# Four layers of cross attention on one core: weighted sums in blocks of three chunks, and mask rows ahead of the wait for the left queries

### Which function is being tuned?

```python
def mha(q, k, v):
    B, Sq, _ = q.shape
    Skv = k.shape[1]
    qh = q.reshape(B, Sq, N_HEADS, D_HEAD).transpose(0, 2, 1, 3)
    kh = k.reshape(B, Skv, N_HEADS, D_HEAD).transpose(0, 2, 1, 3)
    vh = v.reshape(B, Skv, N_HEADS, D_HEAD).transpose(0, 2, 1, 3)
    scores = jnp.einsum('bhqd,bhkd->bhqk', qh, kh) / math.sqrt(D_HEAD)
    attn = jax.nn.softmax(scores, axis=-1)
    out = jnp.einsum('bhqk,bhkd->bhqd', attn, vh)
    return out.transpose(0, 2, 1, 3).reshape(B, Sq, D_EMBED)
```

### Which lines change?

Weighted sums are issued in blocks of three chunks in place of two: at chunks 3, 6 and 9 (in place of 2, 4, 6, 8 and 10), and the last three chunks (in place of two) at step 34. ScalarE's wait before a chunk's first exp becomes one for the chunk that last stood in the same slot. GpSimd's code for the left queries, with its wait for their DMA ahead of a stage's first batch, moves behind the code that issues the mask rows.

```diff
@@ pe_iter8
-                        if g == 1 and c >= 2 and c % 2 == 0:
-                            pe_pv8(pe, go, po, c - 2)
-                            pe_pv8(pe, go, po, c - 1)
+                        if g == 1 and c >= 3 and c % 3 == 0:
+                            for c3 in range(c - 3, c):
+                                pe_pv8(pe, go, po, c3)
...
                     if s == ST_STEPS + 1:
-                        pe_pv8(pe, go, po, NT - 2)
-                        pe_pv8(pe, go, po, NT - 1)
+                        for c3 in range(NT - 3, NT):
+                            pe_pv8(pe, go, po, c3)
@@ act_iter8
                         if g == 0:
-                            wait(act, "pv8", go, c - c % 2 - 2)
+                            wait(act, "pv8", go, c - 3)
@@ pool_iter8
-                if i == -1:
-                    pool.wait_ge(sem("qleft_in"), 16 * 13 * (n + 1))
-                    settle(pool)
-                pool.tensor_tensor(Qleft[pp][0:99, :].rearrange("p (g e) -> p g e", g=4),
-                                   qleft[0:99, i + 1, :].unsqueeze(1).broadcast_to([99, 4, 16]),
-                                   mask4[0:99, :].unsqueeze(2).broadcast_to([99, 4, 16]), ALU.mult)\
-                    .then_inc(sem("qbd_built"), 1)
                 if n == 2:
...
                     pool.dma_start(Kleft[(i + 1) % 2][98:99, :], cmask_d[bass.ds(i + 1, 1), 0, :].bitcast(U8))\
                         .then_inc(sem("mask_loaded"), 16)
+                if i == -1:
+                    pool.wait_ge(sem("qleft_in"), 16 * 13 * (n + 1))
+                    settle(pool)
+                pool.tensor_tensor(Qleft[pp][0:99, :].rearrange("p (g e) -> p g e", g=4),
+                                   qleft[0:99, i + 1, :].unsqueeze(1).broadcast_to([99, 4, 16]),
+                                   mask4[0:99, :].unsqueeze(2).broadcast_to([99, 4, 16]), ALU.mult)\
+                    .then_inc(sem("qbd_built"), 1)
```

### What does the profiler show before the change?

The page is one execution under the profiler, slowest core; times in us unless marked ns, Lnnn a source line. Parts: engine busy times, 40 slices in busy tenths (PEclk is TensorE's granted clock), DMA queues, the critical chain, the costliest instruction groups (busy, mean ns, idle before and its releaser), DMA issues.

```text
span 2228.7 us, 38752 instructions
## 1 busy us (share of the span) xinstructions
PE 2079.6 (93%) x14912; PEld 1474.9 (66%) x14912; DVE 1304.0 (59%) x2373; ACT 1188.6 (53%) x3220; POOL 394.7 (18%) x305
## 2 busy tenths in 40 slices
PE   6899998999899999999999988999999985999998
PEld 4666665565677777777765666666666664666665
DVE  5676761342677777777742666767713645667651
ACT  2466664561666666666643624565640720665664
POOL 5000000131222212211001650101000751001000
PEclk9999998999999999999999988999989987999999
DMA  4425322001000000000001034343200023243310
GB/s 112 104 61 113 71 52 90 1 1 31 21 22 11 22 11 21 12 22 1 1 1 50 1 72 106 75 103 80 51 1 33 1 65 68 62 103 81 82 31 8
DMA packets 28614, 103.43 MB, mean 46 GB/s; under 512 B 11083, under 2 KB 11919, under 8 KB 28047
## 3 DMA queue, kind: packets, MB, share of 16 engines
q1 hardware_dynamic: 27919, 100.72, 19.5%
q0 software_dynamic: 512, 0.23, 0.1%
HBM read 33.34 MB, written 0.41 MB: 15 GB/s over the span
## 4 chain that ended last, share of the span: by engine, by line
PE 76%; DVE 9%; ACT 6%; DMA 3%; issue 3%; SPq 2%; POOL 1%; ACTq 0%; DVEq 0%; POOLq 0%
PE PS L577 10%; PE PS L305 10%; PE PS L1085 9%; PE PS L1103 9%; PE PS L620 9%; PE PS L1070 6%; PE PS L486 5%; DVE mx L678 4%; PE PS L329 3%; ACT PT L643 3%; PE PS L516 3%; PE PS L496 3%; PE PS L795 2%; PE PS L815 1%; DMA Qbd<-nmTl 1%
## 5 line engine op out<-in xcount | busy, mean ns | idle before, releaser
L678 DVE TENSOR_REDUCE mx<-PS 128x1 f32<-128x482 f32 (+1 forms) x936 | 560.0, 648 | 245.5 <-PE PS L486 192.2
L643 ACT ACTIVATE PT<-PS 128x400 f32<-128x400 f32 (+1 forms) x1152 | 500.8, 516 | 297.8 <-PE PS L577 297.6
L577 PE MATMUL PS<-Qbd,Kcat 128*128 128x400 f32 (+1 forms) x1152 | 404.6, 391 | 19.3 <-ACT PT L643 16.0
L486 PE MATMUL PS<-Kcat,Qbd 128*128 128x482 f32 (+1 forms) x864 | 370.0, 445 | 41.5 <-POOL Qbd L693 19.5
L577 PEld LDWEIGHTS PS<-Qbd,Kcat 128*128 128x128 f32 (+1 forms) x1152 | 213.7, 187 | 158.2 <-ACT PT L643 118.6
L1158 DVE TENSOR_REDUCE mx<-PS 128x1 f32<-128x482 f32 (+3 forms) x312 | 205.2, 658 | 151.7 <-PE PS L1085 151.0
L1126 ACT ACTIVATE P<-PS,shift 128x482 f32<-128x482 f32 (+1 forms) x288 | 189.6, 659 | 75.5 <-DVE shift L1162 75.5
L620 PE MATMUL PS<-PT,Vaug 128*32 128x200 f32 (+1 forms) x4608 | 228.1, 339 | 0.0
L1133 ACT ACTIVATE Ph<-PS 128x512 fp32r<-128x512 f32 (+4 forms) x312 | 179.1, 577 | 85.7 <-PE PS L1070 84.2
L486 PEld LDWEIGHTS PS<-Kcat,Qbd 128*128 128x128 f32 x864 | 165.5, 196 | 86.8 <-issue 31.0
L1167 DVE TENSOR_TENSOR Pl<-PS,Ph 128x512 fp32r<-128x512 f32 (+4 forms) x312 | 205.3, 660 | 10.2 <-ACT Ph L1133 9.5
(11 more groups left out here) (156 smaller groups left out, 2789.5 us busy)
## 6 DMA issues: line engine op xcount, KB each, us to landing
Kcat<-kh SPq DMA_DIRECT2D x192, 180.5 KB, 3.9
Kcat<-kl SPq DMA_DIRECT2D x96, 180.5 KB, 5.2
ctxT<-in_ctxT SPq DMA_DIRECT2D x24, 541.5 KB, 4.5
Kleft<-kh SPq DMA_DIRECT2D x192, 45.1 KB
raw<-in_ctxN SPq DMA_DIRECT2D x8, 576.0 KB, 3.7
Kleft<-kl SPq DMA_DIRECT2D x96, 45.1 KB
raw<-in_ctxT SPq DMA_DIRECT2D x8, 541.5 KB, 4.2
WF<-in_wf SPq DMA_DIRECT2D x1, 4096.0 KB, 13.5
```

Of the source, the lines that this page charges most:

```text
L486: last = pe.matmul(out, Qbd[r][:, t // 3, q0:q0 + 128], Kcat[r][:, t // 3, part], start=True, stop=True)
L577: pe.matmul(PS[0:TC[c], 4 + k % 3, 0:GQ], Kcat[po][:, g, TO[c]:TO[c] + TC[c]], Qbd[po][:, g, :], start=True, stop=True).then_inc(sem("st8" ...
L643: act.activation(pt_of(c)[0:TC[c], GQ * g:GQ * (g + 1)], PS[0:TC[c], 4 + k % 3, 0:GQ], ACT.Exp, scale=S8).then_inc(sem("exp8"), 1)
L678: dve.tensor_reduce(mx8[0:rows, u // 3, u % 3:u % 3 + 1], PS[0:rows, u % 3, 0:MC[u % 3]], AX.X, ALU.max).then_inc(sem("max_read8"), 1)
```

### How fast was the old version?

| what | value |
|---|---|
| median of three runs | 2223.57 us (2222.44 to 2227.68) |
| the profiled execution's own time | 2230.58 us |
| its span in the trace | 2228.7 us |
| granted TensorE clock, mean | 0.959 |
| busy: TensorE (PE) | 2079.6 us, 93% |
| busy: VectorE (DVE) | 1304.0 us, 59% |
| busy: ScalarE (ACT) | 1188.6 us, 53% |
| busy: GpSimd (POOL) | 394.7 us, 18% |

### What was expected?

TensorE was taken to bound the score steps of the three 8-wide attention stages. About 17 us for blocks plus 14 us for reordering made 31 us: 2223.6 - 31 = 2192.6, near 2192 us, range 2176 to 2209.

### Did it help?

The edit saved 1.1% of the run time.

The kernel after takes 2202.99 us (median of four runs, 2196.54 to 2205.23), against 2225.62 us for the kernel before beside it. The ratio is 0.9894 with a 95% interval of 0.9867 to 0.9921: 1.1% faster, or about 23 us. The forecast was 2192 us, range 2176 to 2209.

The account below looks back on a forecast made before the run.

Parts of the forecast that it names:

- 14 us for the mask rows: Entry to the masked stage: mask rows issued about 14.4 us earlier, no longer behind GpSimd's left queries; 14 us gained once.
- 17 us for the blocks: Iterations of the three 8-wide attention stages: fewer blocks save 0.7 us in each of 24, about 17 us.
- The lateness of the left queries: Masked stage: only the last three units of a batch need the left queries, much later, so nothing is lost.
- 0.45 us for a boundary: TensorE's score steps: a block costs about 0.45 us beyond its sums; two fewer save about 0.9 us an iteration.
- 0.2 us back through ScalarE: Score steps: blocks of 2.25 us starve ScalarE longer and its exps lag afterwards; 0.2 us taken off.
- the chunk that moves to the tail: One chunk (0.75 us) moves from the score steps to the tail's block, beside VectorE maxima; counted as neutral.
- The forecast's way to a slower end: Score steps: ScalarE runs dry, TensorE waits; 1.5 us lost in each of 24 iterations, ending near 2224 or 2242 us.

### Why the prediction held, and which of its terms were off

The prediction gave 31 us in two terms, 14 us for the mask rows and 17 us for the blocks, and the kernel became about 23 us faster (2225.62 to 2202.99 us). Both mechanisms were right; the term for the blocks was too large. In the trace the entry to the masked stage became 13.6 us shorter and the 21 iterations between a stage's first and last output 12.5 us together.

**The main cause, first half: the mask rows no longer wait for the left queries.** The prediction took GpSimd's wait (14.15 us) and its step (0.29 us) as the gain at the entry to the masked stage. The first maximum there came 7.93 us after VectorE's clearing of the maxima in place of 21.07 us, 13.1 us sooner, and the stage's first output 13.6 us sooner. With the reordering alone that output came 11.5 us sooner. The term was sized well. It missed that the mask rows are later at their first user from their new place: from issue to the first maximum took 2.93 us before, 4.51 us after, and 5.97 us with the reordering alone, at a time when SyncE's queue moves rows of its own. The lateness of the left queries did no harm, as argued: GpSimd's wait for them ends at 1845.88 us in the kernel after, and the first matmul that uses them starts at 1860.53 us.

**The main cause, second half: fewer boundaries between weighted sums and other work.** The prediction counted 0.45 us for a boundary, two fewer in an iteration, 0.2 us back through ScalarE, and nothing for the chunk that moves to the tail: 0.7 us an iteration. The unmasked iteration went from 38.33 to 37.97 us, 0.37 us shorter (37.95 us with the blocks alone). The runs size its terms:

- *A boundary costs 0.34 us, not 0.45 us.* Splitting each of three blocks in two added 1.01 us to the iteration. The chain of the kernel so split gives the same: 0.14 us in the sums and 0.19 us in the matmul behind the added part. The step that failed is the reading of the score matmul ahead of a block: its 0.45 us followed a wait for ScalarE and is as long without a block behind it. In a place without such a wait it takes 0.24 us. Both are in the chain of the kernel before:

```profile
158.52 0.40 ACT PT L643
158.97 0.45 PE PS L577
159.41 0.61 PE PS L496 x2
...
165.56 0.24 PE PS L577
165.80 1.49 PE PS L620 x32
167.29 0.38 PE PS L577
```

  The Trainium skill, "TensorEngine Tiling (Array Packing)", section "Key Properties", says that changing the tiling mode drains TensorE; it gives no time. The longer operation behind a block agrees with it (0.41 us against 0.22 us for the maximum's matmul in the kernel with split blocks), but no run here tells the drain from the other costs of a boundary.

- *The moved chunk is nearly neutral, as forecast.* Moved alone, with six blocks kept, it shortened the unmasked iteration by 0.13 us by the medians and 0.04 us by the means, in one execution.

- *About 0.4 us is lost again, not 0.2 us.* Two boundaries and the chunk make 2 x 0.34 + 0.13 = 0.81 us; 0.37 us was left. The prediction put the loss down to ScalarE, and one pair of runs fits that: with exps of half the length, blocks of three gained 0.8 us by the medians of ten iterations (36.62 to 35.81 us) and 0.7 us by the means. But these iterations scatter by a microsecond, and TensorE's matmuls stood idle behind ScalarE hardly longer with the blocks alone (3.4 and 3.7 us in the five full iterations of each unmasked stage) than before (3.2 and 3.2 us). So that ScalarE takes the 0.4 us is likely, not shown.

**What the prediction didn't see** is that masked iterations gain more: 39.23 to 38.08 us, and 37.94 us with the blocks alone, against 0.37 us in the others. The prediction used one figure for all 24. In the kernel before, TensorE waited at the start of each full masked iteration for the DMA that brings the maxima's rows into the queries (0.64 to 0.89 us), and with the blocks alone never. Moving one chunk alone gave 0.26 us of it, and the reordering alone 0.31 us. In the unmasked stages one of ten iterations began with such a wait. What differs is that GpSimd issues the mask rows within 0.1 us of this DMA; that they slow it is likely, but no run moved them away from it. The full change leaves the wait in two of five masked iterations, which accounts for most of what they take beyond those with the blocks alone.

**The forecast's way to a slower end**, ScalarE run dry in longer blocks, can account for no more than the 0.4 us an iteration that was lost again; it would have needed 1.5 us.

**The parts and the whole.** Run alone, the reordering made the kernel 19 us faster and the blocks 14 us, 33 us together, against 23 us for both. In the stretches that the change touches the traces add up: 14.6 us and 10.8 us alone, 26.1 us for both. The other code of the profiled executions took 1354.1 us before and 1354.9 us after, but 1345.3 us and 1343.5 us in the two partial kernels. That spread, in code that hardly differs, is why the totals don't add up, and it goes with the clock granted to TensorE. Behind the last output the same instructions took 31.59 us at a mean granted clock of 0.84 before and 26.87 us at 1.00 with the reordering alone; the stretch ahead of the masked stage took 178.90 us at 0.91 before and 172.60 us at 0.95 with the blocks alone. The eight matmuls that come first behind that output took 4.65 us with most of them at the lower level (0.50) in the one, and 2.95 us at 1.00 in the other, although TensorE had waited 0.69 us for the output in both. Why the clock was granted differently is open.

### What carries over to other kernels?

An instruction that follows a wait is no measure of what stands behind it: read the cost of a boundary from a place where the chain didn't wait just before, or add boundaries and look at the period. A piece of the chain that belongs to another engine is not time lost by the engine that bounds the stage, which may work beside it; cut that engine's load to see what it costs. In a queue that issues both an urgent transfer and work that waits for something late, put the urgent one first: here this gave half the gain with a few moved lines. And judge a change of 1% by the stretches that it touches, with the granted clock beside them, before its total.

### What was not expected of the hardware?

The mask rows' DMA, the same two transfers issued by GpSimd, took 2.92 to 2.94 us from issue to its first user in the three kernels that issue it with SyncE's queue just done, and 4.51, 5.97 and 6.34 us in the three that issue it while SyncE issues transfers of its own. Weighted sums in blocks of three need 0.72 us a chunk (2.17 us / 3) against 0.75 us in blocks of two (1.50 us / 2), though the instructions are the same.
